# First half of the next unit's weights product issued ahead of the scores, its exponential behind the attended values' copy

**Trace summary.** How to read it: one execution, slowest core, us unless ns; L and a number is a source line. 1 busy time by engine, 2 the same in 40 slices (tenths; PEclk the granted TensorE clock), 3 DMA queues, 4 the chain that set the end, 5 groups by cost and what they waited for, 6 DMA issues and landing times.

```text
span 11313.6 us, 235949 instructions
## 1 busy us (share of the span) xinstructions
PE 9555.3 (84%) x92418; PEld 7521.2 (66%) x92418; DVE 7893.6 (70%) x12876; ACT 6936.6 (61%) x10049; POOL 3134.5 (28%) x1743
## 2 busy tenths in 40 slices
PE   5888888888888888888888888888888888888887
PEld 4666666666666666666666666666666666666666
DVE  5677676776766767767767677676676766766765
ACT  4566665666665666666666566665666665666655
POOL 1223232232222322223223233232232322322223
PEclk8999999999999999999999999999999999999998
DMA  2101111011111111110111101111011111111100
GB/s 43 37 21 24 37 38 36 22 23 37 38 37 26 19 37 38 37 31 15 36 37 37 37 18 27 37 38 37 22 23 37 38 37 26 18 37 38 37 22 22
DMA packets 1695814, 354.98 MB, mean 31 GB/s; under 512 B 1626000, under 2 KB 1629072, under 8 KB 1694608
## 3 DMA queue, kind: packets, MB, share of 16 engines
q1 hardware_dynamic: 1620880, 204.08, 10.5%
q10 hardware_dynamic: 73728, 134.25, 3.2%
HBM read 136.80 MB, written 134.22 MB: 24 GB/s over the span
## 4 chain that ended last, share of the span: by engine, by line
PE 39%; issue 24%; DVE 17%; ACT 13%; POOL 3%; SPq 2%; DMA 1%; ACTq 1%; DVEq 0%; POOLq 0%
PE large L735 11%; PE large L815 4%; PE large L579 4%; PE large L683 3%; PE small L707 3%; PE large L663 2%; POOL pr L1514 2%; PE large L667 2%; ACT ks L973 2%; ACT pr L1031 2%; ACT qm L985 2%; DVE planes L1293 2%; PE large L744 2%; PE large L727 2%; DVE qm L1325 2%
## 5 line engine op out<-in xcount | busy, mean ns | idle before, releaser
L1514 POOL TENSOR_TENSOR pr<-pr 128x1024 bf16<-128x1024 f32 x1024 | 1983.1, 1937 | 3983.8 <-ACT pr L1031 3961.2
L735 PE MATMUL large<-qm,ks 128*128 128x256 f32 x8192 | 2408.4, 446 | 91.6 <-issue 85.7
L735 PEld LDWEIGHTS large<-qm,ks 128*128 128x128 f32 x8192 | 1777.4, 228 | 374.6 <-issue 108.7
L1031 ACT ACTIVATE pr<-large 128x1024 f32<-128x1024 f32 x1024 | 1050.7, 1026 | 1128.4 <-PE large L744 1111.6
L683 PE MATMUL large<-ks,qm 128*128 128x128 bf16 x8192 | 695.1, 249 | 954.3 <-ACT qm L985 603.6
L1298 DVE TENSOR_REDUCE mx<-large 128x16 f32<-128x1024 f32 x1024 | 1206.3, 1220 | 266.5 <-PE large L683 254.7
L1325 DVE TENSOR_SCALAR qm<-large,q_scale,q_bias 64x512 f32<-64x512 f32 x1024 | 775.7, 795 | 706.1 <-PE large L744 621.8
L1521 POOL TENSOR_TENSOR planes<-planes 128x260 f32<-128x260 f32 x256 | 207.7, 811 | 3803.7 <-ACT planes L914 3803.7
L683 PEld LDWEIGHTS large<-ks,qm 128*128 128x128 bf16 x8192 | 600.2, 111 | 984.4 <-issue 983.5
L579 PE MATMUL large<-qp,conv_w 128*128 128x512 bf16 x4608 | 1045.5, 381 | 14.7 <-DVE qp L1215 14.7
L707 PE MATMUL small<-vt,pr 128*128 128x34 bf16 x32768 | 986.3, 178 | 36.5 <-POOL pr L1514 35.9
(11 more groups left out here) (142 smaller groups left out, 18696.7 us busy)
## 6 DMA issues: line engine op xcount, KB each, us to landing
gfo<-x SPq DMA_DIRECT2D x512, 256.0 KB, 3.4
out<-planes ACTq DMA_DIRECT2D x512, 256.0 KB, 2.2
vt<-vs SPq DMA_DIRECT2D x2048, 32.0 KB, 2.9
qm<-pos_t SPq DMA_DIRECT2D x16, 64.0 KB
ks<-c_eye SPq DMA_DIRECT2D x16, 32.0 KB
xt<-L_conv_W SPq DMA_DIRECT2D x2, 144.0 KB
inv_h<-c_inv_h SPq DMA_DIRECT2D x1, 128.0 KB
w_p<-proj_t SPq DMA_DIRECT2D x8, 2.0 KB
```

Of the source, the lines that this page charges most:

```text
L735: nc.tensor.matmul(p[:, a * 256:(a + 1) * 256], ks[:, u % 2, 4 * s + a, :], qm[:, u % 2, 4 * s + a, :], start=a % 2 == 0, stop=False, skip ...
L1031: act(pr[:, s, :, :], slots.get("st", 2 * u + s)[:, :].rearrange("p (a n) -> p a n", a=4), ACT.Exp)\
L1514: eng.tensor_tensor(w.bitcast(bf16)[:, 0::2], w, w.bitcast(bf16)[:, 1::2], ALU.subtract)\
```

**Timings so far.**

| | before |
|---|---|
| device time, median of 3 | 11301.54 us (11293.24 to 11304.27) |
| the profiled execution's own time | 11315.43 us |
| its span in the trace | 11313.6 us |
| PE busy (matmuls) | 9555.3 us, 84% |
| DVE busy | 7893.6 us, 70% |
| ACT busy | 6936.6 us, 61% |
| POOL busy | 3134.5 us, 28% |
| mean granted TensorE clock | 0.93 |

**Task.**

```python
def local_mixer(x1):                      # half of the channels: 8x8 windows, 4 heads of 8 channels
    xw = windows_of_8x8(x1)               # (b * 256, 64 tokens, 32)
    q, k, v = split(einsum('bnc,dc->bnd', xw, w_qkv) + b_qkv)   # and split by heads
    sim = einsum('bhic,bhjc->bhij', q * hc ** -0.5, k) + pos_emb
    attn = softmax(sim, axis=-1)
    return back(einsum('bhij,bhjc->bhic', attn, v))

def global_mixer(x2):                     # the other half: spectrum of the whole image
    fre = rfft2(x2)
    amp = abs(fre) * amp_w + amp_b
    pha = angle(fre) * pha_w + pha_b
    return abs(irfft2(complex(amp * cos(pha) + 1e-8, amp * sin(pha) + 1e-8) + 1e-8))

x = x + conv3x3(quantize(min(1, abs(gn(x)))), sign(W) * mean(abs(W))) + b      # layer 0
z = gn(x)                                                                    # layer 1
x = x + einsum('bhwc,dc->bhwd', concat(local_mixer(z1), global_mixer(z2)), proj_w) + proj_b
```

**Patch.** In each turn `u` of an image, `weights(u + 1, 0)` is issued on TensorE behind `weigh(u, 0)` and ahead of `scores(u + 2)`; before, it opened turn `u + 1` and so came right behind `scores(u + 2)`. Its exponential is issued on ScalarE behind the copy of the attended values of unit `u - 1` and ahead of the window copy, the spectral steps and the quantiser's steps; before, it came behind them. The list that assigns PSUM buffers is changed alike. Units 0 and 9 keep the old place, so 14 of 16 units of each image are changed. No work is added or removed.

```diff
+APART = (0, MIDDLE + 1)
 # plan_section
             if layer1:
                 for u in range(UNITS):
-                    job("st", 2 * u, act_exp, 2 * u + 1)
+                    if u in APART:
+                        job("st", 2 * u, act_exp, 2 * u + 1)
                     if u not in (0, MIDDLE + 1):
                         weigh(u - 1, 1)
...
                     weigh(u, 0)
+                    if u + 1 < UNITS and u + 1 not in APART:
+                        job("st", 2 * u + 2, act_exp, 2 * u + 3)
                     if u + 2 < UNITS:
                         scores(u + 2)
 # TensorE
                     for u in range(UNITS):
-                        eng.wait_ge(act_mt.sem, act_mt.now(i, u + 1))
-                        weights(u, 0)
+                        if u in APART:
+                            eng.wait_ge(act_mt.sem, act_mt.now(i, u + 1))
+                            weights(u, 0)
                         if u not in (0, MIDDLE + 1):
                             weigh(u - 1, 1)
...
                         weigh(u, 0)
+                        if u + 1 < UNITS and u + 1 not in APART:
+                            eng.wait_ge(act_mt.sem, act_mt.now(i, u + 2))
+                            weights(u + 1, 0)
                         if u + 2 < UNITS:
                             scores(u + 2, i, 0)
 # ScalarE
                         if u in (0, MIDDLE + 1):
                             window(u + 2, i, 0)
-                        exponentials(u, 0)
+                        if u in APART:
+                            exponentials(u, 0)
                         if layer0:
                             input0(INPUT_AT[u])
...
                         if u not in (0, MIDDLE + 1):
                             attended(u - 1)
+                        if u + 1 < UNITS and u + 1 not in APART:
+                            exponentials(u + 1, 0)
                         if u + 3 < UNITS and u != MIDDLE:
                             window(u + 3, i, 0)
```

**Outcome.** Faster: a run takes 2.4% less time than it did.

| | before | after |
|---|---|---|
| device time, median of 4 | 11302.91 us (11293.24 to 11319.26) | 11032.63 us (11010.05 to 11070.71) |
| ratio | 1 | 0.9763 (95% interval 0.9733 to 0.9793) |
| the profiled execution's own time | 11315.43 us | 11035.22 us |
| its span in the trace | 11313.6 us | 11033.4 us |
| PE busy | 9555.3 us | 9393.4 us |

The changed kernel is 2.4% faster, 270 us. TensorE does the same matmuls in 162 us less of busy time and stands idle for 118 us less (1758.3 to 1640.0 us, span less busy time).

The account below looks back on a forecast made before the run. Light units were taken as bound by a TensorE-ScalarE loop, heavier ones by VectorE; 263 waits x 2.9 us gave 760 us at most, 60% kept, about 450 us off, so 10850 us, range 10620 to 11100 us.

Parts of the forecast that it names:

- The light units are bound by a loop through TensorE and ScalarE: Before the scores: weights product, then ScalarE's key copy, second exponential and query copy set the pace; TensorE idles 2.69 us.
- A light turn falls from 13.78 to 10.9 us, 2.9 us: Scores to scores, the turn loses the weights product behind the scores, 2.9 us with the slow clock counted.
- 60% of 760 us remain: Of at most 760 us, about 450 us stay, as many turns also hold VectorE work, table loads or quantiser steps.
- the 263 scores that waited for ScalarE: Scores whose turns were each to save 2.9 us, 760 us at most.
- the way to the slower side: Exponential ahead of window copy and spectral steps delays VectorE 1 us in about 7 units of 32 images: about 11400 us; slower 0.04.
- Their PSUM buffer is free: In TensorE's idle 2.69 us before the scores, the moved matmuls, about 2.2 us at full clock, find their buffer free.
- the 93 scores that waited for VectorE's value rest: Scores said to gain next to nothing, as VectorE's own order sets their turn; VectorE busy 11.64 of 12 us in heavier units.
- the slack of the window copy: On ScalarE the window copy comes 1 us later behind the moved exponential, which was said to have slack.

**Why the prediction was right in its direction and range, and which of its sizes were off.**

The prediction was 10850 us (10620 to 11100); the changed kernel took 11032.63 us, ratio 0.9763 (0.9733 to 0.9793). Point by point:

**The main cause.** A turn is here the time from one unit's second-half product to the next one's, the mean over 30 images. In the turns ahead of the convolution the path went through TensorE's product, ScalarE's keys, second exponential and queries, and back to the scores. TensorE stood idle for 2.7 us ahead of the scores, and its granted clock was 0.83 to 0.88 over turns 3 to 8. The change puts the next unit's product into that wait. Turn 4 shows its full worth, 14.28 to 10.11 us, and a run with throwaway matmuls in the wait splits it: they alone, with the product left behind the scores, bring that turn to 12.38 us. So 1.90 us are the clock (scores 1.08 us for 1.86, product 2.3 us for 3.5 with its small matmuls), and the other 2.27 us are the product itself leaving the path, its length at full clock. For the whole kernel the throwaway matmuls in turns 1 to 7 gave 190 us (ratio 0.9832, 0.9815 to 0.9848), some 160 us of it in turns 1 to 8, where the change gives 270 us. The change gives no more than that in the main because VectorE became the limit in turns 5, 6 and 8: with its spectral work thinned in both kernels the change gives 536 us.

**"The light units are bound by a loop through TensorE and ScalarE": right.** With most of VectorE's spectral work of the first eight units left out, and no other change, the kernel took 11306.04 us, ratio 0.9995 (0.9986 to 1.0005).

**"A light turn falls from 13.78 to 10.9 us, 2.9 us": too small where the clock was low, too large where it was not.** The prediction counted the slow clock of the product's eight matmuls, 2.90 us for 1.89, but not that of its small ones nor that of the scores, 1.8 us for 1.08, which stood in its own rows. In turn 4 the gain is 4.17 us. In turns 1 and 2 of the kernel before, by contrast, the granted clock was 0.96 and 1.00 already. One image's turns 1, 2 and 3 (window, length, busy time of PE, PEld, DVE, ACT and POOL, granted clock, DMA share, GB/s):

```profile
5428.54:5442.96 14.42, 11.98 (x149) 9.83 (x147) 11.25 (x19) 9.61 (x13) 3.80 (x2) 1.00 0.41 83
5442.96:5458.21 15.25, 12.68 (x152) 10.42 (x153) 9.34 (x17) 13.99 (x18) 5.68 (x3) 1.00 0.39 81
5458.21:5471.90 13.69, 11.00 (x129) 9.04 (x129) 10.21 (x19) 7.33 (x12) 7.50 (x4) 0.88 0.09 11
```

They gained 1.18 and 1.74 us. Turn 3 gained 1.30 us only, for another reason: with the first exponential moved up, the table load that follows ScalarE's spectral step now comes between keys and queries, on the path. The scores of turn 3 in the changed kernel (L981 keys, L1039 exponential, L993 queries, L687 scores):

```profile
5333.80 1.38 ACT L981 ACTIVATE ks<-large,b_k 32x512 f32<-32x512 f32 x2 [0.71 <-PE large L748]
5335.19 1.28 ACT L1039 ACT_TABLE_LOAD   x1
...
5337.53 1.33 ACT L993 ACTIVATE qm<-qs,head 64x512 f32<-64x512 f32 x2
...
5339.12 1.61 PE L687 MATMUL large<-ks,qm 128*128 128x128 bf16 x16 [1.84 <-ACT qm L993]
```

The wait is 1.84 us where turn 4 has 0.55 us, and the difference is about the load's 1.28 us. In the kernel before no table load stands between keys and queries; in the changed one it does in turns 3, 5, 6, 7, 11 and 13 of nearly every image. That the load is what the turn lost is read from the timeline; no run took it away.

**"60% of 760 us remain": too much, and the step that missed.** The prediction multiplied 2.9 us by the 263 scores that waited for ScalarE, 760 us, and kept 60% of it as a round share. 270 of 760 us is 36%. Of the 263 waits 32 lie ahead of unit 9, whose product keeps its old place, and 62 in turns 1 and 2. The larger part is VectorE's doing. The prediction looked for its limit in the turns that waited for it already. But VectorE's work does not shrink with the turn: turn 4 had 11.51 us of it, now holds 7.03, and the rest is pushed into turns 5 and 6, where VectorE is busy for 29.13 of 30.99 us. Turn 6 grew from 13.76 to 16.68 us, turns 5 to 8 together from 57.24 to 57.71 us. Turns 1 to 4 gained 8.39 us, which is the whole gain of an image, 8.21 us: what turns 10 to 15 add goes again elsewhere. The proof is the pair of kernels with the spectral work of the first eight units thinned: without the change 11306.04 us, with it 10770.31 us, 536 us apart instead of 270. VectorE's order has a smaller part in it: with the division moved ahead of the spectral step the changed kernel fell by 41 us, to 10991.76 us, turns 5 to 8 from 57.71 to 54.96 us (with the thinned work to 50.26 us), and the 414.7 us of waiting for the division turned for the larger part into waiting for the queries and the value rest.

**Luck.** The gain of a slow turn was taken too small and the share that remains too large. The two errors pull in opposite directions, so that 11032.63 us still lies in the range is in part luck. The price of the way to the slower side was a slip as well: 1 us in 7 units of 32 images is 224 us, about 11530 us and not 11400.

**"Their PSUM buffer is free": right in the light turns, wrong with the convolution.** The prediction took the buffer of the product to be free in the wait, and expected next to nothing from the 93 scores that waited for VectorE's value rest, by reason of VectorE's order. The little gain came true; the buffer is a reason that it did not name. The convolution's result also takes a place in the ring of three buffers. Where one stands between the two products, the product's buffer is the one that the queries, keys and values of unit `u + 2` are read from, and the product has to wait for VectorE's value rest as the scores did. The first turn behind the middle shows it, before and then after (L683 and L687 are the scores, L735 and L739 the product):

```profile
5608.62 1.62 PE L683 MATMUL large<-ks,qm 128*128 128x128 bf16 x16 [3.42 <-DVE vs L1306]
5610.04 3.09 PE L735 MATMUL large<-qm,ks 128*128 128x256 f32 x8
```

```profile
5478.98 3.35 PE L739 MATMUL large<-qm,ks 128*128 128x256 f32 x8 [3.42 <-DVE vs L1317]
...
5482.80 1.09 PE L687 MATMUL large<-ks,qm 128*128 128x128 bf16 x16
```

The 3.42 us of idle time stand ahead of the other block, and the turn stays at 18.0 us. In turns 13 and 14 the wait changes its place in the same way, and the 93 waits are these three turns in 31 images. Turns 10 to 15 together gained 1.7 us per image.

**The exponential's move was a side matter in the prediction, and it carries the change.** The prediction named it only for the slack of the window copy and as the strongest way to a slower kernel. The opposite holds: with the product early and the exponential in its old place the kernel took 11616.95 us, ratio 1.0278 (1.0261 to 1.0295), as the matmuls for unit `u + 3` then wait 717.2 us for the buffer that the exponential reads. With the product ahead of the scores, the queries, keys and values of unit `u + 3` take over the product's buffer and no longer one of the scores', so its reader has to come earlier too.

**Of the clock**, the traces of the kernel before, of the changed one and of the one with throwaway matmuls show this: the granted clock is 1.00 in a turn that TensorE fills (turn 4 of the changed kernel, 9.56 of 10.11 us busy), 0.83 to 0.88 in turns 3 to 8 of the kernel before, with 2.0 to 3.2 us of idle time ahead of the scores, and 1.00 again in turn 4 when throwaway work fills that wait. Not every wait does it: in turn 1 of the kernel before TensorE waited 2.21 us ahead of the scores at a mean granted clock of 0.96. Matmuls behind the wait run at the lower of the two levels, 1.2 GHz, until it rises to 2.4 GHz. The Trainium skill, TensorE: Matmul & The Clock Gate, section "What's actually happening", says that "the default state is throttled, and activity releases the throttle"; the 0.88 and 1.00 of turn 4 (11.19 of 13.89 us busy, then 9.56 of 10.11) agree. The Trainium skill, TensorE: Matmul & The Clock Gate, section "HAM oscillation — how this bites in real kernels", advises for a thin matmul that waits for DMA in every tile to restructure the loop so that TensorE stays warm. The wait here is for ScalarE, and the run with the throwaway matmuls shows what a warm TensorE alone is worth in it, some 160 of its 190 us.

What stays open: how the change's 270 us divide between clock and path in the whole kernel, since VectorE limits both kinds of gain in turns 5 to 8. The split of 1.90 and 2.27 us holds for turn 4. Open is also why the stretch from unit 15 to the next unit 0 grew by 1.3 us per image.

**What to carry to other kernels.**

A wait of TensorE can cost its own length and a slow clock behind it: read the granted clock of each such turn, price every matmul block that runs at the lower level, and test the clock's share by filling the wait with work that nobody reads. Before a saving in one turn is multiplied, count the turns in which the change acts, and lay the work of the other engines over the shortened turns; what an engine no longer has time for slides into the next turns and makes it the limit there. When a producer is moved ahead in a ring of buffers, move its reader too, look at who gets that buffer next, and see whether the moved reader was the one that paid for a table load off the path.

**What the runs showed of the hardware that was not expected.**

More matmuls made the kernel faster: with 8 added in each of seven turns of an image the time fell by 190 us (ratio 0.9832, 0.9815 to 0.9848), the granted clock over turns 4 to 8 rising from 0.86 to 0.97. The low clock went with a single short wait: turn 4 of the kernel before, with TensorE busy for 11.19 of its 13.89 us and 2.71 us of the rest ahead of the scores, has a mean granted clock of 0.88.
